# The down product of a mixture-of-experts layer: one fp32 product in the place of three on rounded halves

## The diff under test

The two fp32r halves of w2 and of the gated product go, and with them the rounding by ScalarE, the remainder by VectorE and two of the three down products. w2 is loaded once into a tile of its own (no longer into the end of `gate_b`), and the down product is one fp32 product of w2 with the gated product. The gated products leave the attention's ring for five buffers of their own (before: two, with three each of `u_h` and `u_l` behind them), and are freed by the down product. The gates' broadcast no longer waits for the halves of w2, and its third group (experts 3 to 6) no longer for those of w1 and w3.

```diff
+GATED = 5
-    ... 3: [("v_sum", 2), ("w2_high", 0), ("v_split", 2), ("ln2_stats", 0), ("w2_high", 1), ("w2_high", 2)]})
-    ... 1: [("ln2_stats", 1), ("w2_rest", 0), ("w2_rest", 1), ("w2_rest", 2)],
+    ... 3: [("v_sum", 2), ("v_split", 2), ("ln2_stats", 0)]})
+    ... 1: [("ln2_stats", 1)],
...
-        w2_h, w2_l = (sb(n, [128, STEPS, 128], F32R) for n in ("w2_h", "w2_l"))
+        w2_s = sb("w2_s", [128, STEPS, 128])
...
-        gated_hid = prob[2:4]
+        gated_hid = [sb(f"gated_hid{i}", [128, CH]) for i in range(GATED)]
-        u_h, u_l = ([sb(f"{n}{i}", [128, CH], F32R) for i in range(3)] for n in ("u_h", "u_l"))
-        STAGED = 3 * STEPS * 128
+        STAGED = 2 * STEPS * 128
...
-                            if group.stop * CH > EXPERTS * CH - STAGED // 3:
-                                sp.wait_ge(w2_lo, len(PIECES))
...
             def down(f):
-                pe.wait_ge(f_uh, f + 1)
-                pe.matmul(bank[Y[c]][:, 0:CH], w2_h[:, w, :], u_h[f % 3][:, :], start=(s == 0), stop=False)
-                pe.matmul(bank[Y[c]][:, 0:CH], w2_l[:, w, :], u_h[f % 3][:, :], start=False, stop=False)
-                pe.wait_ge(f_ul, f + 1)
-                pe.matmul(bank[Y[c]][:, 0:CH], w2_h[:, w, :], u_l[f % 3][:, :], start=False,
+                gated_ready(pe, f)
+                pe.matmul(bank[Y[c]][:, 0:CH], w2_s[:, w, :], gated_hid[f % GATED][:, :], start=(s == 0),
                           stop=(s == STEPS - 1)).then_inc(w2_mm, 1)
...
-            def round_u(f):
-                gated_ready(act, f)
-                after(act, w2_mm, f - 2)
-                act.activation(u_h[f % 3][:, :], gated_hid[f % 2][:, :], ACT.Copy).then_inc(f_uh, 1)
...
-            def rest_u(f):
-                dve.wait_ge(f_uh, f + 1)
-                dve.tensor_tensor(u_l[f % 3][:, :], gated_hid[f % 2][:, :], u_h[f % 3][:, :].bitcast(F32),
-                                  ALU.subtract).then_inc(f_ul, 1)
...
-                    after(pool, f_ul, f - 1)
-                    pool.tensor_tensor(gated_hid[f % 2][:, :], hid[f % 2][:, :], gate_b[:, e, :], ALU.mult).then_inc(f_gated, 1)
+                    after(pool, w2_mm, f - GATED + 1)
+                    pool.tensor_tensor(gated_hid[f % GATED][:, :], hid[f % 2][:, :], gate_b[:, e, :], ALU.mult).then_inc(f_gated, 1)
```

More of the change, by code:

```diff
@@ L99, in schedule @@
                     3: [("q_stack", 2), ("k_stack", 2), ("v", 1), ("v_sum", 1)], 5: [("v_split", 1)], 6: [("w2_load", 0), ("w_rest", 1)]})
-    s += attend(1, {0: [("w_rest", 2)], 2: [("v", 2)], 3: [("v_sum", 2), ("w2_high", 0), ("v_split", 2), ("ln2_stats", 0), ("w2_high", 1),
-                                       ("w2_high", 2)]})
-    s += attend(2, {1: [("ln2_stats", 1), ("w2_rest", 0), ("w2_rest", 1), ("w2_rest", 2)],
+    s += attend(1, {0: [("w_rest", 2)], 2: [("v", 2)], 3: [("v_sum", 2), ("v_split", 2), ("ln2_stats", 0)]})
+    s += attend(2, {1: [("ln2_stats", 1)],
                     2: [("ln2_scale", 0), ("ln2_scale", 1)],
@@ L107, in schedule @@
                     3: [("norm", 5), ("up", 0, 1), ("gateT", 0)], 5: [("up", 1, 0)]})
-    table = {(0, 0): [("w_rest", 3)], (0, 1): [("w2_high", 3), ("norm", TILES - 1), ("ln2_stats", 2)],
-             (0, 2): [("ln2_scale", 2), ("ln2_stats", 3)], (0, 3): [("ln2_scale", 3), ("w2_rest", 3)],
+    table = {(0, 0): [("w_rest", 3)], (0, 1): [("norm", TILES - 1), ("ln2_stats", 2)],
+             (0, 2): [("ln2_scale", 2), ("ln2_stats", 3)], (0, 3): [("ln2_scale", 3)],
              (0, 4): [("x2T", 2)], (0, 5): [("x2_rest", 2), ("x2T", 3)], (0, 6): [("x2_rest", 3)],
@@ L202, in build @@
         CH = QT * max(b - a for a, b in CHUNKS)
-        gated_hid = prob[2:4]
+        gated_hid = [sb(f"gated_hid{i}", [128, CH]) for i in range(GATED)]
         silu, hid = ([m[:, 2 * i:2 * i + 2, :].rearrange("p r n -> p (r n)").bitcast(F32) for i in range(2)]
                           for m in (probs_l, probs_h))
-        u_h, u_l = ([sb(f"{n}{i}", [128, CH], F32R) for i in range(3)] for n in ("u_h", "u_l"))
         gate_b = sb("gate_b", [128, EXPERTS, CH])
-        STAGED = 3 * STEPS * 128
+        STAGED = 2 * STEPS * 128
         staged = gate_b.rearrange("p e t -> p (e t)")[:, EXPERTS * CH - STAGED:]
-        w1_in, w3_in, w2_in = (staged[:, i * STEPS * 128:(i + 1) * STEPS * 128].rearrange("p (e i) -> p e i", i=128)
-                               for i in range(3))
+        w1_in, w3_in = (staged[:, i * STEPS * 128:(i + 1) * STEPS * 128].rearrange("p (e i) -> p e i", i=128)
+                        for i in range(2))
         yT = v_s.rearrange("p t d -> p (t d)")[:, 0:CH]
@@ L241, in build @@
         z_stack, z_v, z_ones = sem("z_stack"), sem("z_v"), sem("z_ones")
-        w_hi, w_lo, w2_hi, w2_lo = (sem(n) for n in ("w_hi", "w_lo", "w2_hi", "w2_lo"))
+        w_hi, w_lo = sem("w_hi"), sem("w_lo")
         ln_stats, ln_mv, ln_ve, ln_rs, ln_neg, ln_shift, ln1_xn, ln2_x2 = (
@@ L256, in build @@
             sem(f"r_{n}") for n in ("x2_t", "x2_hi", "x2_lo", "lg_mm", "chain", "exp", "done", "g_t", "g_c"))
-        h1_mm, h3_mm, f_silu, f_hid, f_gated, f_uh, f_ul, w2_mm = (
-            sem(f"f_{n}") for n in ("h1_mm", "h3_mm", "silu", "hid", "gated", "uh", "ul", "w2_mm"))
+        h1_mm, h3_mm, f_silu, f_hid, f_gated, w2_mm = (
+            sem(f"f_{n}") for n in ("h1_mm", "h3_mm", "silu", "hid", "gated", "w2_mm"))
         y_c, y_t, y_out = sem("t_y_c"), sem("t_y_t"), sem("t_y_out")
@@ L390, in _ @@
                     sp.wait_ge(d_max[1], 16)
-                    sp.dma_start(w2_in[:, :, :], w2T.rearrange("p (e i) -> p e i", i=128)).then_inc(d_w2, 16)
+                    sp.dma_start(w2_s[:, :, :], w2T.rearrange("p (e i) -> p e i", i=128)).then_inc(d_w2, 16)
                 if step == "gateT":
@@ L433, in down @@
                     take(Y[c], y_c, 2 * c + 2)
-                if c == 0 and w in [a for a, _ in PIECES]:
-                    pe.wait_ge(w2_lo, [a for a, _ in PIECES].index(w) + 1)
-                pe.wait_ge(f_uh, f + 1)
-                pe.matmul(bank[Y[c]][:, 0:CH], w2_h[:, w, :], u_h[f % 3][:, :], start=(s == 0), stop=False)
-                pe.matmul(bank[Y[c]][:, 0:CH], w2_l[:, w, :], u_h[f % 3][:, :], start=False, stop=False)
-                pe.wait_ge(f_ul, f + 1)
-                pe.matmul(bank[Y[c]][:, 0:CH], w2_h[:, w, :], u_l[f % 3][:, :], start=False,
+                if f == 0:
+                    pe.wait_ge(d_w2, 16)
+                gated_ready(pe, f)
+                pe.matmul(bank[Y[c]][:, 0:CH], w2_s[:, w, :], gated_hid[f % GATED][:, :], start=(s == 0),
                           stop=(s == STEPS - 1)).then_inc(w2_mm, 1)
@@ L647, in _ @@
                         act.activation(hi[:, at, :], w_in[:, at, :], ACT.Copy).then_inc(w_hi, 1)
[L648 to L651, removed]
                 if step in ("q_slow", "k_slow"):
@@ L699, in _ @@
                     act.activation(silu[f % 2][:, :], bank[H1[f % 2]][:, :], ACT.Silu).then_inc(f_silu, 1)
[L700 to L703, removed]
                 if step == "silu_table":
@@ L834, in _ @@
                     normalise(CHUNKS[n])
[L835 to L839, removed]
                 if step == "v_sum":
@@ L933, in _ @@
                     if expert(f) < 0:
-                        after(dve, f_ul, f - 1)
-                        dst = gated_hid[f % 2]
+                        after(dve, w2_mm, f - GATED + 1)
+                        dst = gated_hid[f % GATED]
                     else:
@@ L940, in _ @@
                     dve.tensor_tensor(dst[:, :], silu[f % 2][:, :], bank[H3[f % 2]][:, :], ALU.mult).then_inc(f_hid, 1)
[L941 to L944, removed]
                 if step == "out":
```

## The computation

```python
x = x + tanh(g_xattn) * attention(layernorm(x), ctx)       # 16 heads of 8
h = layernorm(x)
logits = h @ gate_w.T
sel = top_k(logits + expert_bias, 4)
g = softmax of the chosen logits, 0 elsewhere               # tokens x 16
routed = sum over e of g[:, e] * ((silu(h @ w1[e].T) * (h @ w3[e].T)) @ w2[e].T)
shared = (silu(h @ sw1.T) * (h @ sw3.T)) @ sw2.T
x = x + tanh(g_ffn) * (shared + routed)
```

## Baseline

| | before |
|---|---|
| median of 3 runs | 181.38 us (181.06 to 183.85) |
| the profiled execution | 181.19 us |
| span of its slowest core (core 2) | 179.2 us |
| spans of the 8 cores | 165.0 to 179.2 us |
| TensorE busy, whole span | 132.2 us (74%) |
| VectorE / ScalarE / GpSimd busy | 126.5 / 83.4 / 97.6 us |
| DMA moved | 16.33 MB |

### One profiled run, no edit

One profiled execution on the slowest core, in us unless ns is written; L12 is line 12 of the kernel. 1 busy time (PEld: TensorE's weight loads), 2 busy tenths in 40 slices (PEclk: granted clock), 3 DMA queues, 4 the chain that ended last, 5 costly groups with the idle time before them and its releaser, 6 DMA issues.

```text
span 179.2 us, 2560 instructions; the slowest of 8 cores (165.0 to 179.2 us)
## 1 busy us (share of the span) xinstructions
PE 132.2 (74%) x789; PEld 93.4 (52%) x789; DVE 126.5 (71%) x301; ACT 83.4 (47%) x161; POOL 97.6 (54%) x90
## 2 busy tenths in 40 slices
PE   6186496448445349959788599986998769999982
PEld 1054343244433227647446488754785537888840
DVE  0379979767999975978565567997762628677761
ACT  3058527617116666663462433253632635355531
POOL 8423302945994976718671643746644356666630
PEclk9969669655555555556999759999999996999999
DMA  4966431557000000001799468100189999970002
GB/s 93 277 210 237 124 114 63 108 132 239 15 4 0 4 5 0 0 5 43 114 147 158 96 159 172 58 0 0 20 102 133 149 157 147 139 163 0 0 0 59
DMA packets 11678, 16.33 MB, mean 91 GB/s; under 512 B 1130, under 2 KB 6250, under 8 KB 11538
## 3 DMA queue, kind: packets, MB, share of 16 engines
q1 hardware_dynamic: 11246, 15.40, 42.5%
q10 hardware_dynamic: 420, 0.79, 1.4%
HBM read 14.73 MB, written 1.38 MB: 90 GB/s over the span
## 4 chain that ended last, share of the span: by engine, by line
DVE 39%; PE 18%; issue 15%; POOL 12%; DMA 7%; ACT 6%; POOLq 1%; SPq 0%; DVEq 0%; ACTq 0%
POOL probs L1019 11%; DVE q_diag L874 6%; DVE u_l L810 5%; DVE probs_h L940 5%; DMA ctx_s<-in_ctxT 4%; ACT u_h L616 4%; DVE row_max L893 4%; DMA q_diag<-maxT_s 3%; PE bank L473 2%; PE bank L514 2%; PE bank L457 2%; DVE neg_max L899 2%; PE bank L441 2%; PE bank L531 2%; DVE x L912 1%
## 5 line engine op out<-in xcount | busy, mean ns | idle before, releaser
L1019 POOL TENSOR_TENSOR probs<-probs_h,gate_b 128x512 f32<-128x512 f32 x32 | 46.0, 1446 | 38.9 <-DVE probs_h L940 23.4
L810 DVE TENSOR_TENSOR u_l<-probs,u_h 128x512 fp32r<-128x512 f32 x34 | 29.4, 868 | 21.7 <-ACT u_h L616 21.7
L616 ACT ACTIVATE u_h<-probs 128x512 fp32r<-128x512 f32 x34 | 21.3, 630 | 40.9 <-POOL probs L1019 40.2
L457 PE MATMUL bank<-x_h,w_h 128*128 128x512 f32 x68 | 30.1, 442 | 0.2
L458 PE MATMUL bank<-x_h,w_l 128*128 128x512 f32 x68 | 29.0, 426 | 0.0
L459 PE MATMUL bank<-x_l,w_h 128*128 128x512 f32 x68 | 28.6, 420 | 0.0
L940 DVE TENSOR_TENSOR probs_h<-probs_l,bank 128x512 f32<-128x512 f32 x32 | 21.8, 681 | 7.2 <-PE bank L459 6.2
L699 ACT ACTIVATE probs_l<-bank 128x512 f32<-128x512 f32 x34 | 19.9, 584 | 6.0 <-PE bank L459 3.6
L438 PE MATMUL bank<-u_h,w_h 128*128 128x512 f32 x34 | 14.7, 433 | 6.5 <-ACT u_h L616 6.5
L1003 POOL TENSOR_TENSOR probs_l<-probs,probs_h 128x512 f16<-128x512 f32 x16 | 18.6, 1185 | 0.4 <-ACT probs_h L671 0.2
L441 PE MATMUL bank<-u_l,w_h 128*128 128x512 f32 x34 | 15.3, 449 | 3.9 <-DVE u_l L810 3.8
(11 more groups left out here) (118 smaller groups left out, 238.7 us busy)
## 6 DMA issues: line engine op xcount, KB each, us to landing
gate_b<-gate_scr SPq DMA_DIRECT2D x4, 1024.0 KB, 19.0
gate_b<-gate_scr SPq DMA_DIRECT2D x2, 1280.0 KB, 25.8
gate_b<-in_w2T SPq DMA_DIRECT2D x1, 1088.0 KB, 5.8
gate_b<-gate_scr SPq DMA_DIRECT2D x2, 512.0 KB, 9.3
gate_b<-in_w1T SPq DMA_DIRECT2D x2, 320.0 KB, 4.7
gate_b<-in_w3T SPq DMA_DIRECT2D x2, 320.0 KB, 5.2
x_s<-in_x SPq DMA_DIRECT2D x2, 256.0 KB, 6.3
gate_b<-gate_scr SPq DMA_DIRECT2D x2, 256.0 KB, 6.1
```

The costliest lines, as they stand in the source:

```text
L457: pe.matmul(dst[:, :], hi[:, w, :], x2_h[:, at], start=True, stop=False)
L616: act.activation(u_h[f % 3][:, :], gated_hid[f % 2][:, :], ACT.Copy).then_inc(f_uh, 1)
L810: dve.tensor_tensor(u_l[f % 3][:, :], gated_hid[f % 2][:, :], u_h[f % 3][:, :].bitcast(F32), ALU.subtract).then_inc(f_ul, 1)
L1019: pool.tensor_tensor(gated_hid[f % 2][:, :], hid[f % 2][:, :], gate_b[:, e, :], ALU.mult).then_inc(f_gated, 1)
```

## A guess before measuring

TensorE was taken to set the pace in the expert steps. 181.4 + 7 (longer steps) - 6 (waits) - 1 (gates' wait hidden by slower steps) - 1.5 (w2's split) = 180 us, range 176 to 185 with 8 chances in 10.

## On the chip

The edit saved 3.9% of the run time.

The kernel after takes 0.961 of the time before (95% interval 0.956 to 0.965), 174.4 us at the 181.5 us that the kernel before had in the same runs: 7.1 us less. The median of all ten runs after is 176.9 us (172.64 to 177.91); the ratio rests on the three of them in which neither die was slowed and that lay within 1.5% of the fastest, and the profiled execution is not among these. The profiled execution took 175.24 us, its slowest core (core 0) spans 173.4 us, the eight cores 161.1 to 173.4 us.

The account below looks back on a forecast made before the run.

Parts of the forecast that it names:

- TensorE sets the pace, so what leaves VectorE lies mostly beside the path.: Expert steps: TensorE busy all of 10 us in two stretches, so VectorE's 29.4 us of removed remainders mostly do not count.
- A step goes from 2.1 to 2.3 us, and 34 steps cost 7 us.: Expert steps: the fp32 down product, taken as 0.9 us against 0.69, adds 34 x 0.2 = 7 us.
- 6 us of waits go.: Expert steps: of TensorE's 6.5 us idle for u_h and 3.9 for u_l, 6 us go; about 3 for gates stay.
- 1.5 us of w2's split come off attention.: Attention: w2's split leaves VectorE and ScalarE, some 2.5 us of VectorE, of which 1.5 us counted on the path.
- Slower, by a clock that is halved for longer.: Rival: unpaused fp32 products halve TensorE's clock longer; two 5 us stretches give about 186 us; slower by over 2%: 0.21.

## Afterwards

### Why the prediction was wrong

The forecast was 180 us (176 to 185), a gain of 1.4 us. The kernel takes 0.961 of the time before (0.956 to 0.965), 174.4 us: a gain of 7.1 us, outside the range.

The main cause of the gain is that the rounding and the remainder of the gated product are gone. With both put back, and TensorE waiting for them, the kernel took 1.002 of the time before (0.994 to 1.010): nothing of the gain was left, though the one fp32 product, the w2 tile of its own, the five buffers and the earlier broadcast were all kept. With VectorE's subtractions alone put back, read by nobody, it took 0.985 (0.980 to 0.991). By the whole kernel's time VectorE's subtractions are thus 2.4 points or 4.4 us, and about 3 us more are ScalarE's rounding and TensorE's waits. How the gain splits between the two is not settled. The 34 steps are counted here from 0, and each begins with VectorE's product in it: from step 8 to the store of the second chunk's gates, which took 17.6 us before and 14.5 after, the subtractions alone gave back 1.1 us and the rounding with the waits the other 2.0, alike on the eight cores to 0.4 us.

**"TensorE sets the pace, so what leaves VectorE lies mostly beside the path."** This step failed. The prediction read TensorE as busy for 10.00 of 10 us from 105 to 115 us, on core 2. That reading holds for the window: the products came back to back in it, every 0.43 us at the half clock up to 107.7 us and every 0.23 us behind that. But the limit lay elsewhere. The same core in the stretch from step 8 to step 12, which begins in the window and ends 6 us behind it (length, then busy time and instructions of TensorE, its weight loads, VectorE, ScalarE and GpSimd, then clock, DMA share and GB/s), and the waits of TensorE there:

```profile
108.50:121.30 12.80, 12.14 (x50) 8.69 (x48) 12.35 (x34) 5.30 (x10) 6.64 (x4) 1.00 0.32 61
```

```profile
118.63 0.50 PE L441 MATMUL bank<-u_l,w_h 128*128 128x512 f32 x1 [0.53 <-DVE u_l L810]
122.63 0.51 PE L441 MATMUL bank<-u_l,w_h 128*128 128x512 f32 x1 [1.46 <-DVE u_l L810]
```

VectorE was busy for 12.35 of these 12.8 us with its products, the router and a remainder of 0.60 us in every step, and took 3.2 us a step where TensorE needs 2.1. TensorE ran ahead of it and had to wait only behind the window that was read; and the 7.97 us of VectorE in that window are an average: 1.65 of the first 3.5 us, then 6.33 of 6.5. The busy share of TensorE hides such waits in part, as the profile draws each product 0.40 us long where they start 0.23 us apart. Without the remainders the stretch took 9.9 us, and with just the five that fall among the router's instructions put back 12.8 us or more again on all eight cores (the kernel 0.976 of before, 0.955 to 0.997). Of these 2.9 us the next steps give back a part: from step 8 to 17 it was 22.5 us before, 20.7 after and 21.8 with the five. The sum had nothing for any of it. The Trainium skill warns of reading TensorE's busy share: Perfetto Trace Analysis, Identifying the Most-Contended Engine, says that it does not tell how close a kernel is to the limit, because matmuls are pipelined, and names the weight loads' busy share as one measure to read instead. The trace agrees over the whole stretch, with weight loads busy for 8.69 of 12.8 us (68%) against 8.08 of 10 us (81%) in a stretch that TensorE did set. In the window that was read they were busy for 7.94 of 10 us, and would not have warned.

**"A step goes from 2.1 to 2.3 us, and 34 steps cost 7 us."** The single step was priced well: it took 2.25 us, of which the fp32 product has 0.86 us against 0.69 for three fp32r products. The term of 7 us made from it was mis-sized, and this too failed. Three fp32r products on the same short chain made the kernel only 2.2 us faster (0.949, 0.940 to 0.958, against 0.961), as TensorE then waited for the gates instead. The full price shows only where TensorE sets the pace: the nine steps from 8 to 17 took 20.7 us with the fp32 product and 19.2 with the three. What was charged at 7 us cost about 2, and this is the largest error of the sum.

**"6 us of waits go."** Roughly right in size. TensorE's waits for the gated product and what was made of it fell from 6.5 + 3.9 = 10.4 to 4.7 us in the whole of the slowest core, 5.7 us less. In the stretches in which both kernels wait for gates (steps 3 to 8 and 17 to 22) the gain was 2.9 and 2.6 us. How much of these is the shorter chain and how much the DMA of that execution is open, since the cores of one execution differ by 3 to 7 us there.

**"1.5 us of w2's split come off attention."** Attention was 0.9 us shorter at the median (78.5 against 79.4 us), but the six variants of the kernel after, of which one has the rounding of w2 back and none the remainder, had 77.6 to 79.7 us, so this is not resolved.

**"Slower, by a clock that is halved for longer."** It did not happen: the clock was full from step 8 on in core 0, with TensorE back to back for 50 us, and the second chunk's window showed 1.00 in both kernels.

### What to carry to other kernels

Before an engine's work is put down as beside the path, look at the chain of waits in each stretch and not at the busy share of TensorE, which its modelled ends fill up; count its instructions, or weight loads, against a stretch that it does set. Follow the chain past the window too: an engine that runs ahead stays busy while the one that it will wait for falls behind, and here its first wait came 10 us after that began. A price on TensorE has to be multiplied by the steps in which it sets the pace, not by all. And an instruction that is cheap next to an idle engine is paid for where the same engine has a burst of small work (here the router) in the same program order; a stretch that grows by it is not yet the kernel's loss, as the steps behind can give a part back (with five remainders put back, four steps took 3.0 us more and the next five 1.9 us less).

### What the runs showed of the hardware

VectorE and GpSimd held each other up in turns. In the kernel before, core 0, in order of time:

```profile
114.12 0.69 DVE L810 TENSOR_TENSOR u_l<-probs,u_h 128x512 fp32r<-128x512 f32 x1
114.73 1.31 DVE L790 TENSOR_TENSOR masked<-masked,lg 128x64 f32<-128x64 f32 x1
116.07 0.22 DVE L791 TENSOR_REDUCE top<-masked 128x4 f32<-128x64 f32 x1
```

```profile
114.27 1.68 POOL L1019 TENSOR_TENSOR probs<-probs_h,gate_b 128x512 f32<-128x512 f32 x1 [0.85 <-DVE probs_h L940]
```

GpSimd's product started at 114.27 us during the remainder and took 1.68 us; in the kernel after, on the same core, no such product took more than 1.30. VectorE's next instruction, on 64 columns, took 1.31 us and ended with it, at 116.04 against 115.95 us. The same operation in the kernel after, begun between two of GpSimd's, and a later one of 64 columns beside GpSimd's product of 115.26 us, whose counterpart before took 0.22 us:

```profile
115.09 0.22 DVE L769 TENSOR_TENSOR masked<-masked,lg 128x64 f32<-128x64 f32 x1
...
115.60 1.02 DVE L772 SCALAR_TENSOR_TENSOR shifted<-masked,top 128x64 f32<-128x64 f32 x1
```

So a remainder cost more than its 0.60 us when it came first: GpSimd lost 0.4 us to it. VectorE's small instructions were held up in both kernels, only not the same ones. VectorE's product out of PSUM by one SBUF operand, 0.69 us, was not drawn out in this way (0.67 to 0.69 us in all 34 steps of core 0). The Trainium skill states it as a rule: SBUF — State Buffer, SBUF: two separate sides, says that VectorE's instructions with two SBUF inputs and GpSimd's share a port pair under an exclusive lock, held for the whole instruction, and the other one blocks. The trace agrees, with 1.31 us against 0.22 us for one instruction.

An fp32 product of 512 columns held TensorE for 0.86 us and one in fp32r for 0.23 us, at full clock, 3.7 to 1. The Trainium skill, FP8 and Floating Point Precision, TensorE Precision Notes, has true fp32 as four passes through the array.
